# A convolution, attention and mixture-of-experts layer on one core: the order lists of five engines rewritten, the conv output stored in another order, row copies moved

### What is the reference?

```python
x = x + relu(conv3x3(group_norm(x), binarized kernel))
t = x as tokens (3136 per image)
t = t + attention(layer_norm(t))      # softmax of keys over positions, of queries over heads' channels
t = t + moe(layer_norm(t))            # 8 experts, 64 -> 256 (gelu) -> 64, the 2 best per token
```

### Which lines change?

Every order number is written anew, one for each step and engine, on a scale of 160.56, and with them the turn in which a step stands (for instance `route_d`, `queue_a`, `queue_b`, `sorted`, `sc` are first in the turn after `route_c`). The convolution goes in eight batches of seven rows instead of seven of eight, and ScalarE writes its output to `conv_y` so that `yt` reads 64 neighbouring columns instead of every 49th. `out` adds its product into `x_tok` instead of writing `R`; layer 1 of the layer norm works in place in `xn2` (the tile `keys` under another name); `ln_x` is gone. A new step `rw` on ScalarE copies `x_tok` and `xn2` to `R` late, behind the wait for the scatters; `tok` waits for `rw`, `k` of the next pair waits for `rw` and `xg`. `rt`'s two products share one fill of a PSUM bank.

```diff
-SPAN = 366.1
+SPAN = 160.56
...
-    ("gs", ((),), 0, dict(pe=(116.4, 1.49), act=(214.7, 8.91), dve=(111.3, 2.97))),
+    ("gs", ((),), 0, dict(
+        pe=(47.95,),
+        act=(7.08,),
+        dve=(49.37,))),
...
-    ("qn", BATCHES, 1, dict(dve=(166.7, 3.61), pool=(155.4, 5.36))),
+    ("qn", BATCHES, 1, dict(
+        dve=(69.12, 70.61, 74.94, 76.19, 80.03, 81.28, 85.23,),
+        pool=(71.5, 72.58, 76.3, 77.56, 83.9, 84.98, 86.59,))),
...
+    ("rw", BATCHES, 1, dict(
+        act=(117.38, 121.69, 131.76, 133.9, 138.87, 141.77, 149.83,))),
...
-    ("route_d", ((),), 1, dict(dve=(387.1, 1.76))),
+    ("route_d", ((),), 2, dict(
+        dve=(0,))),
...
-    ("sc", tuple((j,) for j in range(J)), 1, dict(pool=(394.8, 2.88))),
+    ("sc", tuple((j,) for j in range(J)), 2, dict(
+        pool=(2.91, 3.95, 9.22, 10.26, 11.3, 12.34, 13.38, 14.42, 19.69, 20.73, 21.77, 22.81, 33.65, 42.31, 43.35,
...
+             102.89, 103.93, 104.97, 106.01, 107.05, 108.09,))),
...
+    ("b_ld", dict(
+        sp=(0.02, 10.97, 25.61, 28.66, 35.7, 44.36, 47.38, 114.22, 117.66, 121.94, 133.67, 150.48))),
...
+    ("b_sc", dict(
+        pool=(4.99, 15.46, 29.42, 38.08, 67.27, 79.67, 97.62, 115.38, 127.4, 144.2, 150.23, 158.22))),
...
                 if name == "tok" and not (isinstance(n, int) and n == 0):
-                    for free in all_drained(n, *((-1, ("out", b)) for b in range(NB - BANKS, NB))):
-                        sp.wait_ge(*free)
-                        sp.sem_inc(S["loading"], 1)
+                    sp.wait_ge(*at("xn_act", n, 0))
+                    sp.sem_inc(S["loading"], 1)
                     load_tok(n)
...
-                    act.activation(conv_y[:, BL * b:BL * b + BL], src[:, 0:BL], ACT.Relu) \
+                    turned_to = conv_y[:, :].rearrange("k (j p) -> k j p", p=64)[:, :, CROWS * HW // J * b:CROWS * HW // J * (b + 1)]
+                    act.activation(turned_to, src[:, 0:CBL].rearrange("k (p j) -> k j p", j=J), ACT.Relu) \
                         .then_inc(pre_free(n, fill), 1)
...
+                elif name == "rw":
+                    b = a[0]
+                    js = slice(JB * b, JB * b + JB)
+                    act.wait_ge(*at("normed_dve", n, NB + b + 1))
+                    act.wait_ge(*at(f"scattered{b}", n, 0))
+                    act.copy(R[:, js, 0:C], x_tok[:, js, :])
+                    act.copy(R[:, js, COL_X:COL_X + C], xn2[:, js, :]).then_inc(S["xn_act"], 1)
                 elif name == "xg":
                     b = a[0]
-                    act.wait_ge(*at("normed_dve", n, NB + b + 1))
-                    act.copy(R[:, JB * b:JB * b + JB, COL_X:COL_X + C], ln_x[:, b % 2, :, :]) \
-                        .then_inc(S["xn_act"], 1)
                     act.wait_ge(*filled(n, name, b))
...
-                    cols = conv_y[:, :].rearrange("k (p j) -> k j p", j=J)
+                    cols = conv_y[:, :].rearrange("k (j p) -> k j p", p=64)
...
-                        normed = ln_x[:, b % 2, :, :]
-                        if b < 2:
-                            dve.wait_ge(*filled(n - 1, "xg", NB - 1))
-                            dve.wait_ge(*at("xn_act", n, 0))
-                        else:
-                            dve.wait_ge(*filled(n, "xg", b - 2))
-                            dve.wait_ge(*at("xn_act", n, b - 1))
-                    dve.tensor_tensor(normed, centred, rstd[:, js].unsqueeze(2).to_broadcast([128, JB, C]), ALU.mult) \
+                    dve.tensor_tensor(centred, centred, rstd[:, js].unsqueeze(2).to_broadcast([128, JB, C]), ALU.mult) \
...
+                    if b == 0:
+                        dve.wait_ge(*filled(n - 1, "xg", NB - 1))
+                        dve.wait_ge(*at("xn_act", n, 0))
...
-                    dve.wait_ge(*at(f"scattered{b}", n, 0))
                     js = slice(JB * b, JB * b + JB)
-                    dve.scalar_tensor_tensor(R[:, js, 0:C], src, bkr[:, 1:2], x_tok[:, js, :], ALU.add, ALU.add) \
+                    dve.scalar_tensor_tensor(x_tok[:, js, :], src, bkr[:, 1:2], x_tok[:, js, :], ALU.add, ALU.add) \
```

More of the change, by code:

```diff
@@ L96 @@
[L96 to L113, removed]
@@ new lines @@
+    ("cv", CONV_BATCHES, 0, dict(
+        pe=(57.29, 62.98, 82.72, 94.73, 103.22, 107.54, 129.95, 137.06,),
+        act=(64.53, 68.79, 87.6, 105.73, 108.1, 114.92, 139.88, 150.85,))),
+    ("tok", ((),), 0, dict(
+        sp=(153.5,))),
+    ("yt", BATCHES, 0, dict(
+        pe=(151.55, 155.26, 156.93, 167.76, 171.99, 173.83, 178.45,),
+        dve=(164.87, 165.43, 170.04, 173.25, 175.93, 177.55, 180.86,))),
+    ("ln_m", tuple((0, b) for b in range(NB)), 1, dict(
+        dve=(8.41, 8.94, 13.76, 14.3, 16.45, 21.91, 22.45,))),
@@ new lines @@
+    ("ln_x", tuple((0, b) for b in range(NB)), 1, dict(
+        dve=(10.02, 12.15, 14.84, 19.23, 20.84, 22.99, 23.53,))),
+    ("ln_sq", tuple((0, b) for b in range(NB)), 1, dict(
+        act=(11.65, 14.97, 16.58, 20.43, 22.7, 24.73, 26.82,))),
+    ("ln_v", tuple((0, b) for b in range(NB)), 1, dict(
+        dve=(13.22, 15.91, 19.76, 21.38, 24.06, 25.46, 29.29,))),
+    ("ln_r", ((0,),), 1, dict(
+        dve=(30.45,))),
+    ("ln_c", tuple((0, b) for b in range(NB)), 1, dict(
+        dve=(33.36, 33.9, 34.44, 35.46, 41.5, 47.39, 48.83,))),
@@ new lines @@
+    ("ln_r", ((1,),), 1, dict(
+        dve=(108.29,))),
+    ("ln_c", tuple((1, b) for b in range(NB)), 1, dict(
+        dve=(111.2, 111.73, 112.27, 115.25, 115.79, 116.81, 119.73,))),
+    ("xg", BATCHES, 1, dict(
+        pe=(113.37, 113.94, 114.66, 119.37, 120.01, 122.23, 126.28,),
+        act=(109.73, 115.37, 116.68, 119.79, 121, 124.44, 126.52,))),
+    ("rw", BATCHES, 1, dict(
+        act=(117.38, 121.69, 131.76, 133.9, 138.87, 141.77, 149.83,))),
+    ("lg", BATCHES, 1, dict(
+        pe=(115.52, 116.45, 117.98, 122.8, 125.38, 127.53, 128.43,),
+        dve=(116.68, 117.65, 119.6, 124.09, 127.27, 128.66, 129.63,))),
@@ L156, in program @@
             if engine in at:
-                steps.append((BLOCK_AT[i] + at[engine] * (BLOCK_AT[i + 1] - BLOCK_AT[i]), len(steps), name, (i,), 0))
+                steps.append((at[engine][i], len(steps), name, (i,), 0))
     for name, args, behind, at in STEPS:
         if engine in at:
-            first, distance = at[engine]
-            for k, a in enumerate(args):
-                slot = first + distance * k
+            assert len(at[engine]) == len(args), name
+            for slot, a in zip(at[engine], args):
                 steps.append((slot % SPAN, len(steps), name, a, behind + int(slot // SPAN)))
@@ L958, in pre @@
                     pe.wait_ge(*at("gate_dve", n, GATE_A + ROUTE_A))
-                    ins = pe.matmul(dst[:, 0:CLASSES], (ones if a[0] == 0 else before)[:, :], cnt[:, :],
-                                    start=True, stop=True)
+                    pe.matmul(dst[:, 0:CLASSES], ones[:, :], cnt[:, :], start=True, stop=True)
+                    ins = pe.matmul(dst[:, 128:128 + CLASSES], before[:, :], cnt[:, :], start=True, stop=True)
                 elif name == "qt":
@@ L1148, in ln @@
                 js = slice(JB * b, JB * b + JB)
[L1149 to L1150 removed]
+                src = x_tok[:, js, :]
+                centred = (xc if layer == 0 else xn2)[:, js, :]
                 sums, var, rstd, t = (lnv[:, layer, i, :] for i in range(4))
```

176 lines of the change are left out of this document (120 added, 56 removed).

### Where does the old version spend its time?

One profiled execution on the slowest core, in us unless ns is written; L12 is line 12 of the kernel. 1 busy time (PEld: TensorE's weight loads), 2 busy tenths in 40 slices (PEclk: granted clock), 3 DMA queues, 4 the chain that ended last, 5 costly groups with the idle time before them and its releaser, 6 DMA issues. The chain is left out here.

```text
span 3491.0 us, 60486 instructions
## 1 busy us (share of the span) xinstructions
PE 2975.2 (85%) x16878; PEld 1612.7 (46%) x16878; DVE 2231.3 (64%) x5060; ACT 1878.1 (54%) x3186; POOL 1867.5 (53%) x1837
## 2 busy tenths in 40 slices
PE   3787787989998988989898989999898977569996
PEld 2554555554544454544545544545445444123342
DVE  3677778686958576766768586767677676323232
ACT  2424243365645656565646556555656544448885
POOL 0006244264655647373746556473737465767777
PEclk9988787899999999999999899999999998889998
DMA  8304323142525242333425242433434231234442
GB/s 226 84 23 112 83 73 102 58 114 72 150 68 140 80 126 83 106 107 91 128 59 150 69 137 77 121 89 97 116 94 110 65 93 54 77 96 132 129 111 62
DMA packets 406812, 345.90 MB, mean 99 GB/s; under 512 B 258190, under 2 KB 347029, under 8 KB 400657
## 3 DMA queue, kind: packets, MB, share of 16 engines
q1 hardware_dynamic: 343632, 260.62, 28.4%
q0 software_dynamic: 53760, 78.84, 6.7%
q10 hardware_dynamic: 9088, 2.47, 0.4%
HBM read 261.66 MB, written 147.47 MB: 117 GB/s over the span
## 5 line engine op out<-in xcount | busy, mean ns | idle before, releaser
L640 POOL DMA_INDIRECT rows<-R,place_at x784 | 802.9, 1024 | 573.8 <-issue 515.0
L646 POOL DMA_INDIRECT out<-o_sb,xb x624 | 660.9, 1059 | 714.2 <-DVE o_sb L1478 409.6
L794 ACT ACTIVATE h_sb<-psum,w2b 128x512 f32<-128x512 f32 x624 | 394.2, 683 | 333.0 <-PE psum L978 329.1
L890 PE MATMUL psum<-xpad,conv_w 128*64 128x448 f32 x2688 | 540.4, 553 | 10.0 <-ACT xpad L723 7.5
L978 PE MATMUL psum<-xts,w1b 64*128 64x512 f32 x1248 | 386.6, 693 | 58.1 <-issue 30.4
L987 PE MATMUL psum<-h_sb,w2b 128*64 128x512 f32 x1248 | 355.7, 650 | 48.9 <-ACT h_sb L794 48.4
L890 PEld LDWEIGHTS psum<-xpad,conv_w 128*64 128x64 f32 x2688 | 189.1, 139 | 324.0 <-issue 311.4
L646 POOL DMA_INDIRECT out<-o_sb,xpad x272 | 269.4, 990 | 100.4 <-issue 82.8
L757 ACT ACTIVATE conv_y<-psum 128x448 f32<-128x448 f32 x112 | 60.5, 541 | 362.2 <-PE psum L890 362.2
L913 PE MATMUL psum<-WT,conv_y 128*112 128x256 f32 x896 | 233.8, 393 | 11.8 <-DVE QT L1401 6.5
L622 POOL TENSOR_TENSOR QT<-QT,q_sum 112x512 f32<-112x512 f32 x112 | 120.6, 1083 | 228.0 <-DVE q_sum L1426 226.6
(11 more groups left out here) (230 smaller groups left out, 5453.9 us busy)
## 6 DMA issues: line engine op xcount, KB each, us to landing
rows<-rows SPq DMA_DIRECT2D x236, 264.0 KB, 6.0
xb<-rows SPq DMA_DIRECT2D x156, 264.0 KB
x_tok<-in_x SPq DMA_DIRECT2D x16, 1568.0 KB, 7.5
w2b<-w2x SPq DMA_DIRECT2D x312, 65.0 KB
w1b<-w1x SPq DMA_DIRECT2D x312, 64.2 KB
xpad<-rows SPq DMA_DIRECT2D x68, 264.0 KB, 2.8
raw<-in_x SPq DMA_DIRECT2D x32, 448.0 KB
raw<-in_x SPq DMA_DIRECT2D x32, 440.0 KB
```

The costliest lines, as they stand in the source:

```text
L640: pool.indirect_dma_start(rows[:, :], bass.IndirectOffsetOnAxis(ap=place_at[:, j:j + 1], axis=0), R[:, j, :], None) \
L646: pool.indirect_dma_start(out_rows, bass.IndirectOffsetOnAxis(ap=block_rows[:, t, COL_ID:COL_ID + 1].bitcast(U32), axis=0), tokens[:, t, : ...
L794: act.activation(h_sb[:, e, q, :], psum[:, HB0 + e, :], ACT.Gelu, bias=w2b[:, i, e, 2 * C + q:2 * C + q + 1]).then_inc(S["h_ready"], 1)
L890: ins = pe.matmul(dst[64 * i:64 * i + 64, 0:BL], conv_w[:, t, :], xpad[:, i, r0:r0 + ROWS, dx:dx + HW], start=(t == 0), stop=(t == 5))
```

### What were the times without the change?

| | us |
|---|---|
| median of three runs | 3497.23 (3487.35 to 3500.07) |
| profiled execution | 3493.38 |
| its span, first to last instruction | 3491.0 |
| TensorE busy | 2975.2 (85%), mean granted clock 0.919 |
| VectorE busy | 2231.3 (64%) |
| ScalarE busy | 1878.1 (54%) |
| GpSimd busy | 1867.5 (53%) |

### What was expected?

TensorE's work, with a ring through GpSimd as check, was taken to bound the kernel: work 159.8, border 3.6, clock 5, waits 4 made 172.4 us a loop turn instead of 192.0; with the other turns -257 us, so 3240 (3110 to 3390).

### Faster or slower?

The kernel now needs 5.7% less time.

The changed kernel takes 3295.18 us (median of 4 runs, 3294.36 to 3299.39) against 3498.63 for the kernel before on the same chip: ratio 0.943, 95% interval 0.941 to 0.945. Forecast were 3240 (3110 to 3390), so the direction and the range held, and 203 us were gained where 257 were forecast. The profiled execution took 3299.4 us, its span is 3297.3.

What follows compares the result with a forecast made beforehand.

Steps and rivals of the forecast that it cites:

- What bounds the kernel: Loop turn of 192.0 us: TensorE fullest, 162 of work, 11.5 of clock, 18.7 of waiting; GpSimd's chain also one turn long.
- a ring of one turn's length through GpSimd: Scatters, `qn`, then `qb`, `out`, layer 1, gate and routing, whose last step releases the next turn's scatters.
- TensorE's work: Loop turn: `yt`'s faster weight loads save between 0 and 4.1 us, middle 2 taken; work 161.8 to 159.8.
- Border: Jump back at the end of a loop turn: TensorE's standstill of 3.6 us stays.
- Clock: Loop turn: 5 us lost to TensorE's slow clock instead of 11.5, as the fullest clock of any loop turn was 0.97.
- Waits: TensorE's loop-turn waits beyond the border: 4 us of at most 15.1, as `qn` comes 3 us late and stops `qb`.
- GpSimd governs: Rival, chance 0.15: GpSimd's waits for blocks and routing form again, 178 us a turn, 3330 us in all.
- The ring as a check: Second count of the loop turn: scatters leaving GpSimd's way save 13.2 us, sooner `route_d` 5, giving 173.8 us.
- the lower end: 165.7 us a loop turn, if all 8.1 us of `ln_c`'s wait for the copy to `R` went too.
- Costed at nothing: Loop turn of 172 us: ScalarE's extra copies and evictions, GpSimd's 137 us, VectorE and SyncE loads all covered, no cost.
- SyncE's queue: Rival, chance 0.07: loads, clears and `x_tok` behind the last row scatter stall at the turn's end; 3553 us.
- Other turns: Outside the loop: turn 5 -12 us, 15 -17, 16 -17, turns 1 to 4 -40, turn 17 and tail 0, start +5.

Runs made afterwards that it cites:

- e3: Changed kernel with four row scatters moved ahead of the first `qn`, which comes 5.3 us later; 3350.1 us, ratio 0.958.
- e5: Changed kernel with six row scatters moved to where GpSimd waited for two finished blocks; 3225.2 us, ratio 0.923.
- e7: Changed kernel with `yt` reading every seventh column instead of 64 neighbouring ones, same amount of work; 3353.7 us, ratio 0.959.
- e1: All of the change's code but the order numbers of the kernel before; 3499.9 us, ratio 1.001 to the kernel before.
- e4: Changed kernel with turns 6 to 14 written out instead of the hardware loop, same order within a turn; 3229.7 us, ratio 0.923.
- e9: e6 with one more edit: VectorE adds `yt`'s third batch right behind the second; 3169.3 us, ratio 0.907.
- e12: e9 plus the scatter edit of e2 and one block scatter moved behind the last seven row scatters; 3115.8 us, ratio 0.891.
- e2: Changed kernel with six row scatters moved behind the last `qn`, so the first `qn` can come 5.3 us sooner; 3315.3 us, ratio 0.947.
- e6: Changed kernel with the edits of e4 and e5 together; 3172.9 us, ratio 0.907.
- e11: The kernel of e6 run once more, as base for other runs on the same chip; 3193.4 us, ratio 0.914.
- e8: Changed kernel with one more 128x448 copy on ScalarE into a spare tile in each `rw`; 3294.9 us, ratio 0.942.

### Why was the prediction right, and where it was off?

**What bounds the kernel: right.** TensorE with 162 of work, and a ring of one turn's length through GpSimd. e3 shows that a later `qn` lengthens the turn by most of its delay (4.3 of 5.3 us), e5 that an earlier one pays.

**TensorE's work: mis-sized.** "I take the middle, 2 us." Measured are 5.3 us of busy time per turn, above the upper bound of 4.1, because that bound let the busy time fall by the third that a load gets shorter (205 to 137), while it fell by 42% (12.5 to 7.3). By the cacheline rule that the prediction cited (the Trainium skill, "Advanced Engine Details and Errata", Memory Cachelines) the whole bound was to go; e7, a stride alone, agrees with it. What the prediction did not see is that the worth depends on the order: nothing came of it in e1, 58 us in the new one. All work together fell by 9.1 by the crude count. Half-clock time that falls into idle time costs no work; if it is left out, by the clock records of the traces, work is 163.3 us a turn before, 160.0 in e7 and 154.5 after. So the layout has 5.5 of 8.8; at which products the other 3.3 went no run shows.

**Border: mis-sized.** "3.6 us stay." It was 5.0 at each border, 4.5 a turn, and 8 us a turn with the slow stretch behind it (e4). The step took it as unchangeable, since "no list removes it"; writing the turns out does.

**Clock: mis-sized.** 5 us taken, 10.8 measured. The reason given was that the waits that go are of the kind that the better turn had fewer of. By the earlier trace rows that turn had no fewer: TensorE is idle in it for 189 - 168.89 = 20.1 us, more than the mean of 18.7. Nor did the waits go: three of them remained, and the clock fell at nearly every one. Besides it fell in the gate, in five of the nine turns, with no wait of over 0.4 us ahead, a term that the prediction did not have. Where waits go the clock mostly rises, from 0.94 to 0.96 (e4, e5), 0.97 (e9's nine turns at 167.7 us) and 0.98 (e12); but it is 0.92 in e2, and 0.95 to 0.96 in e6 and e11, which have the edits of e4 and e5 together.

**Waits: the step that failed.** 4 us taken, and 16.6 less the border's 4.5, that is 12, measured: 4.5 ahead of `qb`, 2.7 at `yt`, 2.6 at `b_xt`, the rest small. The mechanism was right: `qn` 3 us late by GpSimd's true step of 1.32, and TensorE standing ahead of `qb` for it. But the 71.9 us from first scatter to `qn` took GpSimd to be free of waits, as it was in the earlier trace rows. In the new order it waits 7.3 us there for finished blocks. That is the mechanism of the rival *GpSimd governs*, at 0.15: its 178 us per turn are nearer to the measured 180.1 than the forecast's 172.4. e5 takes these waits away and comes to 173.5. Besides, `yt`'s wait of 2.7 us for VectorE, in whose list `queue_a` stands ahead of the third addition, was overlooked; e9 shows it.

**The sum held partly by luck.** Border, clock and waits came out 14.8 us a turn above the forecast, and work 7.1 below it; only the difference, 7.7, shows in the turn (180.1 against 172.4). The measured 3295 is nearer to that rival's 3330 than to 3240, and the range had been drawn to take in most of that case.

**The ring as a check** agreed with the sum for the wrong reason: it counted what leaves GpSimd's way and not what the new order makes it wait for. And `ln_c`'s lost wait, the lower end, gave nothing by itself (e1).

**Costed at nothing: right, but for GpSimd,** whose 137 us of 172 left out the waits above. ScalarE's cover is shown by e8. SyncE's row loads wait 556.3 us in nine turns at `EARLY`, 62 a turn against 13 in the earlier trace rows, and no one waits for them; the first starts 125.6 us into the turn shown (116 forecast). That cover is thin: in e2, where TensorE comes sooner, rows were late. The rival on the slow side, SyncE's queue, did not come: loads take 5.6 us there.

**Other turns.** Forecast and measured: turn 5 -12 and -3, turn 15 -17 and -9, turn 16 -17 and -27, turns 1 to 4 -40 and -49, turn 17 and tail 0 and -2, start +5 and +3, loop turns -176 and -107. All of the miss is in the full turns, where the same waits stand.

### What carries over to other kernels?

When a new order is costed, walk each in-order engine that lies on the ring through its new list and look for what it must wait for there, not only for the sum of its instructions: six scatters moved into two waits gained 70 us. To shorten one of two paths of nearly the same length can bring nothing, where to shorten both pays (e2 against e12); look then at the clock as well as at the waits, since it was the clock that ate e2's gain, for a reason that stays open. Price a wait on TensorE with the slow stretch behind it, and try a loop written out before taking its border as fixed.

### What did the hardware show unexpectedly?

- The border of a hardware loop cost 8 us per iteration (180.1 against 172.2 in e4): 5.2 us less of idle time on TensorE, the rest largely the half clock behind it. The code written out, nine turns long, showed no such price.
- TensorE's clock fell to 1.2 GHz also without a wait of over 0.4 us ahead, in the stretch of the gate's small products: for up to 24 us in e2, and in two turns of the kernel before for 13.7 and 17.1 us, with TensorE busy throughout. It does not do so in every turn of one execution: in e6 one turn of nine was spared, 163.7 us long where the others take 168 to 171. What decides it stays open.
- A weight load that reads columns 28 bytes apart takes 212 ns, one of neighbouring columns 140, and the product behind it 285 against 227.
